# Six score banks, per-token scaling of the latent probabilities and a new order of the local tiles in a four-batch attention and feed-forward layer

### What is the reference?

```python
lsc = where(lmask, einsum('bhsd,bhnd->bhsn', GQ, GK) / sqrt(8), -inf)
lp  = softmax(lsc, axis=-1)                       # per token and latent head
rem = einsum('bhsn,bhnd->bhsd', lp, GV) -> [s, 64] @ r_out_w
local = softmax over 64 keys of each window block, times V
out = (gl * local + gr * rem) @ w_out             # gl, gr: sigmoid gates of Q
x = layernorm(x + out)
x = layernorm(x + ffn(x))                         # silu, two gelu layers of 512, w3
```

### Which lines change?

- Batches 0 and 1's local tiles use six banks in turn instead of four, and the row maxima eight slots instead of four. Their tile pairs come in the order of batches 0 0 0 1 0 1 1 1 instead of in turn.
- The latent probabilities are summed on VectorE per token and head, their reciprocals (128 x 32) are taken there, and GpSimd multiplies the probabilities by them ahead of the transposes. The matmuls that made the sums, the 128x512 reciprocal and the 128x512 product are gone; ScalarE copies the latent values out of PSUM.
- The spreading of the queries over head masks goes from VectorE to GpSimd for batches 1, 2 and 3; one of the two operations that split x1 goes from VectorE to ScalarE.
- Weights and constants are loaded by ScalarE's queue; the copy of the feed-forward weights into staging (wstage) is issued by GpSimd after the masks have landed, where it had been issued ahead of everything else on that queue.
- The low-half sums follow the local tiles of batches 0 and 1 instead of lying between them, and the branch comes earlier: batch 1's output projection, the transposes of x1 and batch 2's first latent scores are now behind it.

```diff
-RT_AT = NT + 2
+RT_AT = NT + 4
...
-         + [(b, k + i) for k in range(NT, NSC, 2) for b in (0, 1) for i in range(2)]
+         + [(b, NT + 2 * p + i) for b, p in ((0, 0), (0, 1), (0, 2), (1, 0), (0, 3), (1, 1), (1, 2), (1, 3)) for i in range(2)]
          + [(2, k) for k in range(NSC)] + [(3, k) for k in range(NSC)])
 LOCAL = [tile for tile in ORDER if tile[1] >= NT]
 BOTH = range(2 * NT, 2 * NSC)
 RING = (3, 0, 1, 2)
+WIDE_RING = (3, 0, 1, 2, 4, 5)
+BANK = [WIDE_RING[(t - 2 * NT) % 6] if 2 * NT <= t < 2 * NSC else RING[t % 4] for t in range(len(ORDER))]
...
-        misc = [(bank[6], bank[7]), (bank[4], bank[5]), (bank[6], bank[7]), (bank[6], bank[7])]
-        rem_bank = [bank[0], bank[3], bank[0], bank[0]]
+        misc = [(bank[4], bank[5]), (bank[6], bank[7]), (bank[6], bank[7]), (bank[6], bank[7])]
+        lat = [(bank[6], bank[7]), (bank[7], bank[6]), (bank[6], bank[7]), (bank[6], bank[7])]
+        rem_bank = [bank[6], bank[7], bank[0], bank[0]]
+        lat_values = [bank[6], bank[7], bank[6], bank[6]]
 
         fb = [(bank[4], bank[5])] * 2 + [bank[4:8], bank[0:4]]
 
         def sbank(t):
-            return bank[RING[t % 4]]
+            return bank[BANK[t]]
+
+        def held_by(t):
+
+            return max(s for s in range(t) if BANK[s] == BANK[t])
...
-        nmax = sb("nmax", [P, 4, UB], F32R)
+        nmax = sb("nmax", [P, 8, UB], F32R)
         tg = sb("tg", [P, S])
+        lsum, lrec = sb("lsum", [P, B, NT, LH]), sb("lrec", [P, B, NT, LH])
...
-            for i in range(2):
-                nc.gpsimd.memset(att[i]["vbd"][:, :, :, :], 0.0).then_inc(vbd_zero, 1)
+            nc.gpsimd.memset(att[0]["vbd"][:, :, :, :], 0.0).then_inc(vbd_zero, 1)
+
+            def spread_queries(b):
+
+                pool.wait_ge(q_ready, b + 1)
+                for h in range(HG):
+                    nc.gpsimd.tensor_scalar(of(b, "qx")[:, h, :], of(b, "q32")[:, :], c("hmask")[:, h:h + 1], None, ALU.mult).then_inc(q_spread[b], 1)
+
+            def scale_latents(b):
+
+                pool.wait_ge(lat_rec, b + 1)
+                for k in range(NT):
+                    n = lats(k)
+                    part = of(b, "plat")[:, k, :, 0:n]
+                    nc.gpsimd.tensor_tensor(part, part, lrec[:, b, k, :].unsqueeze(2).to_broadcast([P, LH, n]), ALU.mult).then_inc(lat_scaled, 1)
...
             def scores_phase(b, f):
+                scale_latents(b)
...
+                if b == 2:
+                    spread_queries(3)
...
+            spread_queries(1)
+            scale_latents(0)
+            nc.gpsimd.memset(att[1]["vbd"][:, :, :, :], 0.0).then_inc(vbd_zero, 1)
+            scale_latents(1)
             for t in range(4 * NG):
                 add_halves(t)
+            spread_queries(2)
...
+            def move_remote(b):
+                act.wait_ge(full["rnum"], b + 1)
+                act.wait_ge(v_ready, 16 * b + 16)
+                nc.scalar.activation(of(b, "remn")[:, :], lat_values[b][:, :], ACT.Copy).then_inc(rem_ready, 1)
...
+            def high_x1(b):
+
+                act.wait_ge(full["xt"], b + 1)
+                nc.scalar.activation(xh[b % 2][:, :], misc[b][1][:, :], ACT.Copy).then_inc(xh_ready, 1)
...
+            a, e = WEIGHT["gates"]
+            act.dma_start(ws[:, WEIGHT["k"][0]:a], wall[:, WEIGHT["k"][0]:a]).then_inc(w_in, 16)
+            act.dma_start(cst[:, :], const[:, 0:NHELD]).then_inc(c_in, 16)
+            act.dma_start(ws[:, e:NWEIGHT], wall[:, e:NWEIGHT]).then_inc(w_in, 16)
...
+                if i == 3:
+                    spread_values(0, [0, 1])
+                if 4 <= i < 8:
+                    turned(0, i - 4)
                 if i == 5:
-                    act.wait_ge(ff_in, 16)
-                if i % 2 == 1 and 5 <= i < 15:
-                    sum_low_halves((i - 5) // 2)
-                if 3 <= i < 7:
-                    turned(0, i - 3)
+                    spread_values(0, [2])
+                if i == 7:
+                    spread_values(0, [3])
+                if i == 8:
+                    move_remote(0)
                 if 9 <= i < 13:
                     turned(1, i - 9)
-                if 0 <= i < 4:
-                    spread_values(0, [i])
-                if 12 <= i < 16:
-                    spread_values(1, [i - 12])
+                if i in (9, 11, 12, 13):
+                    spread_values(1, [(9, 11, 12, 13).index(i)])
+                if i == 15:
+                    move_remote(1)
             exp(BOTH[-1] - 1)
             exp(BOTH[-1])
-
+            act.wait_ge(ff_in, 16)
             move_q(2)
+            sum_low_halves(0)
+            sum_low_halves(1)
             move_k(2)
+            sum_low_halves(2)
+            sum_low_halves(3)
+            sum_low_halves(4)
             move_gq(2)
             move_v(2)
             spread_values(2, range(P // W))
+            high_x1(0)
             exp(at(2, 0))
             exp(at(2, 1))
+            high_x1(1)
...
-            def remote_norm(b):
-                dve.wait_ge(full["rden"], b + 1)
-                nc.vector.reciprocal(of(b, "rrec")[:, :], misc[b][1][:, :]).then_inc(rem_rec, 1)
-                dve.wait_ge(rem_rec, b + 1)
-                dve.wait_ge(full["rnum"], b + 1)
-                nc.vector.tensor_tensor(of(b, "remn")[:, :], misc[b][0][:, :], of(b, "rrec")[:, :], ALU.mult).then_inc(rem_norm, 1)
+            def sum_latents(b, k):
+
+                dve.wait_ge(p_ready, at(b, k) + 1)
+                nc.vector.tensor_reduce(lsum[:, b, k, :], of(b, "plat")[:, k, :, 0:lats(k)], AX.X, ALU.add).then_inc(lat_summed, 1)
+
+            def latent_rec(b):
+                dve.wait_ge(lat_summed, NT * b + NT)
+                nc.vector.reciprocal(lrec[:, b, :, :], lsum[:, b, :, :]).then_inc(lat_rec, 1)
 
             def gate_remote(b):
                 dve.wait_ge(gates_in, 32 * b + 32)
                 dve.wait_ge(full["rem"], b + 1)
                 nc.vector.scalar_tensor_tensor(of(b, "tr")[:, :], of(b, "tr")[:, :], 1.0, rem_bank[b][:, :], ALU.add, ALU.mult).then_inc(rem_gated, 1)
 
+            def local_rec(b):
+                dve.wait_ge(full["den"], b + 1)
+                nc.vector.reciprocal(of(b, "rrec")[:, :], misc[b][1][:, :]).then_inc(den_rec, 1)
...
-                nc.vector.tensor_copy(xh[b % 2][:, :], misc[b][1][:, :]).then_inc(xhl, 1)
-                dve.wait_ge(xhl, 2 * b + 1)
-                nc.vector.tensor_tensor(xl[b % 2][:, :], misc[b][1][:, :], xh[b % 2][:, :].bitcast(F32), ALU.subtract).then_inc(xhl, 1)
+                dve.wait_ge(xh_ready, b + 1)
+                nc.vector.tensor_tensor(xl[b % 2][:, :], misc[b][1][:, :], xh[b % 2][:, :].bitcast(F32), ALU.subtract).then_inc(xhl, 2)
...
+                    if k == NT + 1:
+                        for i in range(NT):
+                            sum_latents(b, i)
+                        latent_rec(b)
                     if k in L1_AT:
                         silu(f, L1_AT.index(k), fb[f][0], fb[f][1])
-                remote_norm(b)
 
             def mix_phase(b, nxt, f):
                 if nxt:
                     pool_tokens(b + 1)
                 gate_remote(b)
+                local_rec(b)
                 combine(b)
                 if nxt:
                     spread_latents(b + 1)
@@ -706,9 +771,7 @@
                     dve.wait_ge(hl_ready[1][0], turn(1, KC))
                     silu(2, 0, *pair(0))
                 residual(b)
-                if nxt:
-                    spread_queries(b + 1)
...
-            for t in range(NT, 2 * NT):
-                row_max(t)
-            spread_queries(1)
+            sum_latents(0, 0)
+            sum_latents(0, 1)
+            row_max(4)
+            sum_latents(0, 2)
+            row_max(5)
+            sum_latents(0, 3)
+            latent_rec(0)
+            row_max(6)
+            row_max(7)
             for t in BOTH:
                 row_max(t)
-                if t >= BOTH[3]:
+                if t == BOTH[1]:
+                    for k in range(NT):
+                        sum_latents(1, k)
+                    latent_rec(1)
+                if t % 2 == 1 and t > BOTH[1]:
                     transpose(t - 3)
-                if t == BOTH[-3]:
-                    remote_norm(0)
-            for t in BOTH[-3:]:
-                transpose(t)
-            largest_of_partitions()
+                    transpose(t - 2)
             gate_remote(0)
-            set_flag()
-            remote_norm(1)
-            combine(0)
+            transpose(BOTH[-2])
+            transpose(BOTH[-1])
             pool_tokens(2)
             gate_remote(1)
+            local_rec(0)
+            combine(0)
+            local_rec(1)
             residual(0)
             combine(1)
             normalise(0, 0, x1_ready)
+            largest_of_partitions()
             spread_latents(2)
+            set_flag()
             residual(1)
             split_x1(0)
-            spread_queries(2)
-            normalise(1, 0, x1_ready)
```

(124 more changed lines are left out.)

43 lines of the change are left out of this document (19 added, 24 removed).

### What did one profiled run look like?

How to read it: one execution, slowest core, us unless ns; L and a number is a source line. 1 busy time by engine, 2 the same in 40 slices (tenths; PEclk the granted TensorE clock), 3 DMA queues, 4 the chain that set the end, 5 groups by cost and what they waited for, 6 DMA issues and landing times.

```text
span 297.9 us, 7762 instructions
## 1 busy us (share of the span) xinstructions
PE 228.5 (77%) x3419; PEld 157.2 (53%) x3419; DVE 162.1 (54%) x300; ACT 125.3 (42%) x243; POOL 82.2 (28%) x101
## 2 busy tenths in 40 slices
PE   2069789886796443559989978988888979899980
PEld 0025465364244341236645766765456768688880
DVE  0035643367678668403788861457875965821044
ACT  1024647368600620103654583336644442694300
POOL 4093002122300101001245250062573424060023
PEclk9999977598779757555899997989999999999997
DMA  8899610000100300000000000012000000100002
GB/s 281 253 184 357 192 30 4 2 7 6 34 2 4 87 27 0 2 4 2 5 3 0 3 0 2 0 48 73 2 2 2 1 2 0 35 0 2 0 0 70
DMA packets 8275, 12.91 MB, mean 43 GB/s; under 512 B 688, under 2 KB 5504, under 8 KB 8176
## 3 DMA queue, kind: packets, MB, share of 16 engines
q1 hardware_dynamic: 7360, 6.81, 8.9%
q0 software_dynamic: 880, 5.58, 5.2%
HBM read 11.07 MB, written 3.93 MB: 50 GB/s over the span
## 4 chain that ended last, share of the span: by engine, by line
PE 58%; DVE 19%; ACT 9%; issue 8%; DMA 4%; SPq 1%; POOL 0%; POOLq 0%; DVEq 0%; ACTq 0%
PE bank L845 17%; PE bank L822 9%; PE bank L906 5%; DMA cst<-const 4%; PE bank L831 4%; PE bank L815 4%; DVE rrec L614 3%; ACT vbd L418 3%; PE bank L804 3%; PE bank L921 3%; DVE rrec L628 2%; DVE pT L587 2%; PE bank L896 2%; PE bank L977 2%; DVE x L609 2%
## 5 line engine op out<-in xcount | busy, mean ns | idle before, releaser
L845 PE MATMUL bank<-hh_f,w 128*128 128x512 f32 x112 | 46.6, 416 | 6.7 <-POOL hl_f L339 3.4
L580 DVE TENSOR_REDUCE nmax<-bank 128x8 fp32r<-128x512 f32 (+3 forms) x48 | 29.3, 617 | 40.4 <-PE bank L822 31.4
L845 PE MATMUL bank<-hl_f,w 128*128 128x512 f32 x112 | 44.6, 399 | 0.0
L319 POOL TENSOR_TENSOR hs<-pT 128x256 f32<-128x256 f32 x32 | 23.0, 733 | 46.1 <-DVE pT L587 46.1
L386 ACT ACTIVATE ploc<-bank 128x512 f32<-128x512 f32 x32 | 19.1, 599 | 27.6 <-PE bank L831 26.1
L822 PEld LDWEIGHTS bank<-k,qx 32*32 32x32 f32 x2048 | 23.7, 114 | 12.0 <-issue 12.0
L339 POOL TENSOR_TENSOR hl_f<-h32a_f,hh_f 128x512 fp32r<-128x512 f32 x12 | 15.2, 1279 | 52.1 <-ACT hh_f L440 52.1
L822 PE MATMUL bank<-k,qx 32*32 32x64 f32 x2048 | 27.4, 247 | 2.8 <-issue 2.6
L845 PEld LDWEIGHTS bank<-hh_f,w 128*128 128x128 f32 x112 | 21.5, 192 | 13.8 <-issue 4.5
L831 PE MATMUL bank<-nmax,identr 128*128 128x512 f32 (+3 forms) x48 | 24.9, 550 | 2.1 <-DVE nmax L580 2.1
L845 PEld LDWEIGHTS bank<-hl_f,w 128*128 128x128 f32 x112 | 21.5, 192 | 4.8 <-issue 0.5
(11 more groups left out here) (120 smaller groups left out, 422.8 us busy)
## 6 DMA issues: line engine op xcount, KB each, us to landing
wstage<-wff POOLq DMA_DIRECT2D x1, 2560.0 KB, 11.4
w<-wstage POOLq DMA_DIRECT2D x1, 2560.0 KB, 10.3
xTs<-xT SPq DMA_DIRECT2D x4, 256.0 KB, 3.7
x<-x SPq DMA_DIRECT2D x4, 256.0 KB, 5.2
tl<-gstage SPq DMA_DIRECT2D x4, 256.0 KB, 3.4
tr<-gstage SPq DMA_DIRECT2D x4, 256.0 KB, 3.9
out<-x SPq DMA_DIRECT2D x4, 256.0 KB, 2.3
ws<-wall SPq DMA_DIRECT2D x2, 128.0 KB, 7.2
```

Source lines behind the costliest of these rows:

```text
L319: nc.gpsimd.tensor_tensor(of(b, "hs")[:, g, S // 2 * half:S // 2 * half + S // 2].rearrange("p (n w) -> p n w", w=W), keys[:, 0, :, :], ke ...
L580: nc.vector.tensor_reduce(nmax[:, t % 4, :], sbank(t)[:, 0:UB * n].rearrange("p (u n) -> p u n", n=n), AX.X, ALU.max, negate=True).then_in ...
L845: last = nc.tensor.matmul(ps[:, :], wm, xm, start=(m == 0), stop=(m == len(terms) - 1))
```

### What were the times without the change?

| what | value |
|---|---|
| time, median of 3 runs | 296.77 us (295.54 to 297.8) |
| the profiled execution's own time | 299.77 us |
| its span | 297.9 us |
| PE (TensorE) busy | 228.5 us, 77% of the span |
| DVE (VectorE) busy | 162.1 us, 54% |
| ACT (ScalarE) busy | 125.3 us, 42% |
| POOL (GpSimd) busy | 82.2 us, 28% |
| the chain that ended last | PE 58%, DVE 19%, ACT 9%, issue 8%, DMA 4% |
| mean granted TensorE clock | 0.873 |

### Did it help?

The kernel now needs 10.8% less time.

The changed kernel took 267.77 us (median of 4 runs, 263.77 to 268.86) against 297.28 us before: a ratio of 0.8922, 95% interval 0.8782 to 0.9062. The forecast was 275 us, 265 to 286. The ratio takes the two of the four runs with the higher mean granted clock, 266.94 and 263.77 us (0.901 and 0.924); the other two (0.887 and 0.889) count as a slower state, and by the medians alone it would be 0.9007.

The account below looks back on a forecast made before the run. The prediction took chains of waits, not one full engine, to set the time where the change acts. Its terms, 7 + 7 + 3.9 + 1 + 3 = 22 us, gave 275 us, range 265 to 286.

Parts of the forecast that it names:

- The start: Kernel start: constants, landing 12.39 us after 2.60 us, come 6 to 8 us earlier with the staging copy held back: 7 us.
- The reciprocal of the latent sums: Line 614, three batches: 9.8 us on the chain goes with the product behind it; 7 us counted after replacement work.
- Between the local tiles and batch 2's scores: VectorE is the chain there; spread queries (1.58 us) leave it and batch 0's earlier sum helps: 3 us together.
- The local stage: First local stage, batches 0 and 1: sum matmuls go, about 3.9 us; six banks give a denser pair start, 1 us.
- The branch: Between local tiles and batch 2's scores: its 3.56 us of issue stays, perhaps partly covered, within that stretch's 3 us.
- the way to a slower end: GpSimd delays, early branch costing some 5 us, start saving only 2 us: about 300 us; thought unlikely, chance of slower 0.03.
- GpSimd, the main part of that way: Batch stages: latent scaling and query spreading on GpSimd delay key sums and split halves, 4 to 6 us in each.

### Why the kernel became faster by more than forecast

The change took the kernel from 297.28 to 267.77 us, a ratio of 0.8922 (0.8782 to 0.9062). The main cause is the new order of work, and the work taken from VectorE, between the local tiles of batches 0 and 1 and batch 2's first scores: this stretch fell from 46.9 to 30.4 us between the two traces. With the old order put back there the kernel took 10.2 us longer, with VectorE's work put back 9.1 us, each uncertain by some 5 us. The second cause is the loads, which alone took 7.1 us (5.0 to 9.1) off the kernel before. The forecast was 275 us. The direction and the range held, and that the sum came near is in part luck: the reciprocal was priced too high and the stretch far too low, and these errors partly offset each other.

- **The start: forecast 7 us, for the constants landing 6 to 8 us earlier once the staging copy is held back and they are second in a queue of their own. Right in direction, too small in size, and near in the end by luck.** With the loads alone changed, GpSimd first used the constants at 4.84 instead of 15.04 us, and the first local score came at 26.0 instead of 36.5 us. Of these 10.5 us the time kept 7.1 (5.0 to 9.1), as TensorE was idle 11.7 us in the local stage instead of 7.9, most of it in one issue gap of 3.64 us that was 1.18 us before. The forecast had no such loss in it. Which of the two parts of the edit made the start shorter was not separated.

- **The reciprocal of the latent sums: forecast 7 us, since the chain of waits showed it three times with 9.8 us in all. This step failed.** In the kernel before, with the whole normalisation left out and nothing put in its place, the time fell by only 4.1 us (2.5 to 5.7), at a lower granted clock. For batch 1 some 1.7 us came of 3.35 us less work, as VectorE then waited 1.59 us for TensorE's local sums; in the changed kernel, with the reciprocal and the product (4.05 us) put back at this place, the stretch ahead of batch 1's combined output grew by 3.1 us. In batches 2 and 3 the stages took 61.6 and 104.1 us without it, and 61.6 and 103.9 us in a run that kept it; before, at a slightly lower clock, 63.7 and 105.6. There TensorE had done hidden-layer matmuls during the 3.25 us of the reciprocal and was idle for the result 0.42 us in batch 2 and 1.29 us in batch 3. A piece on the chain that another engine has work to fill is worth at most what that engine sat idle, not its length. In the changed kernel batch 2's stage took 64.3 us at a clock of 0.87, 63.7 at 0.86 before: TensorE was busy 0.9 us less and idle 1.5 us more, with a new wait of 2.54 us ahead of the latent values.

- **Between the local tiles and batch 2's scores: forecast 3 us, for the queries leaving VectorE and batch 0's earlier sums, beside batch 1's share of the reciprocal. This term was mis-sized; 16.5 us of span left the stretch.** In the traces the largest part of what was missed is order. With two pieces of the old order put back (batch 1's reciprocal behind batch 0's residual; the second half of batch 1's layer norm and the transposes and split of x1 ahead of batch 2's first scores), and no work added, the stretch grew by 8.0 us; batch 2's stage, which had held some of that work, fell by 2.4, so the two together grew by 5.6. With the reciprocal, the product and the queries put back on VectorE in the new order, 5.6 us of work, the stretch grew by 4.8 us. Some 2.5 us more can be clock: with the loads alone changed, the same instructions as before took 44.4 instead of 46.9 us, at 0.90 instead of 0.78 in the first part. These make 15.3 of the 16.5 us, if they add; they were not put back together, and what the earlier branch gave was not isolated. Both orders could have been read before: VectorE's 3.75 us wait for batch 0's output projection stood in the trace with 3.35 us of independent work right behind it, and batch 2's scores need none of batch 1's layer norm.

- **The local stage: forecast 3.9 us for the sum matmuls and 1 us for six banks. The sum was near the 5.7 us of the traces, its parts were not.** With the normalisation left out alone the stage did not become shorter (45.7 us, 45.2 before), though TensorE was busy 1.9 us less. With four banks in the changed kernel TensorE was idle 7.8 us in it, in four runs with six banks 4.0 to 5.1: about 2.7 us or more for the banks. The rest moves with the granted clock, which differed between executions of the same instructions.

- **The tile order: no term of its own in the forecast; it helps batch 0's sums come earlier. It does nothing that can be seen.** With the pairs in turn again the ratio was 0.8911 (0.8832 to 0.8991), and the local stage and the stretch behind it took 55.2 us, 54.6 in the changed kernel.

- **The branch: forecast to stay, perhaps partly covered. It stayed:** 3.56 us of issue before, 4.53 after, on the chain both times. TensorE sat idle 5.21 us ahead of its first matmul behind it in the changed kernel, with no releaser but issue. Of the way to a slower end that the forecast named, this part came true: the earlier branch was to hold batch 1's projection back by some 5 us, and the projection began at 87.20 us, 6.7 us after its operand was ready, with VectorE idle 6.65 us for it. The stretch fell all the same. The Trainium skill says ("Runtime: NRT & Kernel Launch", section "Instruction fetch mechanics") that a taken branch whose target is not already in the engine's instruction memory stops it until that part is fetched; the trace agrees: in the gap of each kernel the DMA queue that the profile calls instruction moved one packet of 0.02 MB. It does not say for which engine, nor how much of the gap the packet accounts for.

- **GpSimd, the main part of that way: it did not come.** GpSimd's busy time rose from 82.2 to 111.2 us. It was on the chain in batch 2, with 5.0 us of splitting and 6.2 us of spreading batch 3's queries, but what TensorE newly waited for it was 0.77 us, ahead of the transposes behind this work; its waits for the split and the hidden layer there, 1.00 and 1.71 us, had stood before with 1.00 and 1.77.

### What carries over to other kernels?

Price a piece on the chain by the idle time of the engine that waits for it, not by its own length: where that engine has other work, removing the piece moves the chain to that work and gains little. In a stretch led by one engine, look for its waits that have independent work right behind them and for work that the next stage doesn't need; here a new order gave 5.6 to 8.0 us of span and less work 4.8, and by the times (10.2 and 9.1 us, each uncertain by some 5) the two can't be told apart. Hold large copies that are needed late behind the small ones that the first instructions wait for.

### What did the hardware show that was not expected?

- The granted TensorE clock of the same instructions differed between executions: the local stage took 39.5 us at a mean of 0.83 in the changed kernel and 44.5 us at 0.65 (between 1.2 and 2.4 GHz) with VectorE's later work put back, and batch 2's stage 64.3 us at 0.87 in the changed kernel and 59.4 us at 0.97 with four banks in the stage ahead. A stage's length is to be compared with its clock beside it.
- GpSimd's product of 128x512 elements by a column took 1564 ns, where VectorE did four in 1.58 us.
- A 64 KB store of the gates took 8.07 us in the stretch of the staging copy, where the median of such stores before was 2.4 us.
- With the staging traffic beside the first scores, five traces show an issue gap of 3.2 to 3.8 us at one place of TensorE's program, where two kernels without it have 1.2 and 2.0 us; with the old tile order it is 2.19 us, with 1.64 us shortly ahead of it. In the changed kernel one packet of 0.02 MB of the instruction queue moved in the gap, while the DMA engines moved 376 GB/s; the cause is not shown.
